# VectorE draws 12 tiles' scores instead of 8; maximum's product inside the fifth group's probes, masks ahead of draws, small steps between scaling and rounding

## The chip, the cores and the metric

The kernel runs on all 8 cores of one Trainium2 chip. Every core runs the same program on its own 512 rows of the result and exchanges nothing with the others. The metric is device microseconds of the slowest core.

## What is computed

A layer norm with a ReLU, then one graph attention layer in hyperbolic coordinates, then a residual sum. Cut to what matters here (N = 4096 nodes, 128 features):

```python
h = jnp.maximum(_layernorm(x, axis=-1), 0.0)
logx = logmap0(h, c)                 # per node: a length times the direction of h
Wx = logx[:, 1:] @ W_gcn
h_in = logmap0(proj(expmap0([0, Wx], c), c), c)
h = h_in @ W_att
e = h @ a_att[:F_] + (h @ a_att[F_:]).T
att = jax.nn.softmax(jnp.where(adj > 0, e, MASK_FILL), axis=1)
emb = proj(jax.nn.elu(att @ h), c)
out = expmap0(jax.nn.sigmoid(logmap0(emb, c)), c)
return x + out
```

The softmax runs over a row, so the row's own term `h @ a_att[:F_]` cancels and every node j has one weight exp(score j), whatever the row. The score of a node is one product of its features with a fixed vector. The attention is then one product of features, scaled by that weight, with the 0/1 matrix of edges.

## The kernel before

**Data.** The 4096 nodes lie in 32 tiles of 128 (partition = node). Eight groups of four tiles (GT = 4) drive the first stage, eight chunks of four tiles (CT = 4) the second. The scalar columns (lengths, scores, weights) are worked out in two batches, batch 0 for groups 0 to 3 and batch 1 for groups 4 to 7 (SPLIT = 4).

**First stage.** VectorE takes statistics of a tile (line 414), centres and clips it to `z` (line 418). ScalarE squares and sums `z` (line 282); for the last two tiles VectorE does this (line 695). TensorE transposes the four tiles of a group (line 869), ScalarE copies the transpose out of PSUM (`keep_zT`, line 292), and TensorE multiplies it by a matrix of 23 probe columns and one draw column (`probes`, lines 877 and 880). The probes serve only a guard that compares lengths at the end. The draw column holds the score vector. For groups below EXACT the product is fp32 with 24 columns (line 877); from EXACT on it is bf16 with the 23 probe columns alone (line 880), and the scores come from VectorE instead: `draws(t)` (line 425) multiplies a tile by the vector `v_b` and sums, one instruction and the reading of its accumulator per tile.

**Columns.** `lengths(b)` (lines 509 to 549) and `columns(b)` (from line 552) are chains of short VectorE instructions, interleaved by hand with longer work: they are Python generators, and each `next` lets out the instructions up to the next `yield`. ScalarE supplies their logarithms and exponentials: `seeds` (297, 298), `roots` (303, 304), `logarithms` (308, 309), `weights_of` (313). `columns(0)` needs the maximum score over all partitions: line 561 reduces, TensorE spreads it (line 904), line 566 reduces again to `negD`. Line 313 makes the weights `pp`, and VectorE makes `pw2` (575) and the scale `gs` (579).

**Second stage.** Per chunk n, ScalarE scales the four tiles (`full`, line 323) and rounds them to fp16 (`ghi`, line 326), together `high(n)`. VectorE makes the masks `mask` of the four tiles (`masks(t)`, line 604, edges times the weight's power of two) and the remainder `glo` (`low(n)`, line 595, which needs `ghi`). TensorE adds four products of `ghi` with masks (line 911, 128x512), then the sum products of the chunk before (line 917), then four products of `glo` with the same masks (line 911). So its order is high 0, low 0, high 1, sums 0, low 1, and so on: 64 products at line 911. The last chunk also has the sums of chunks 4 to 7. Then come the outputs (lines 954, 959) and an epilogue on VectorE and ScalarE.

**Order.** Every engine runs its instructions in the order written; semaphores join them. TensorE's order in the first stage is: transposes g, then probes g-1; the maximum's product stands after transposes 6, probes 6 ahead of transposes 7, and probes 7 inside chunk 4. ScalarE's order after the squares of group 6 is: `keep_zT(6)`, squares of tiles 28 and 29, weights 0, seeds 1, high 0, roots 1, high 1, logarithms 1, high 2, weights 1, high 3, `keep_zT(7)`, high 4 to 7. VectorE's order is in the diff. `Chain` objects (`step`, `col_step`) count the started instructions on a semaphore, and `end` waits for all started so far; `variances(b)` and `columns(b)` share the counter `column_step`. Edges arrive in eight transfers on POOL's queue, all issued early.

Of the kernel before, what the change touches and what calls it, by code (L numbers as in the profile page):

```python
# [20 lines left out]
P = 128  # L21
N = 4096
F = 128
TILES = N // P
# [14 lines left out]
SPLIT = 4  # L39
PARTS = (0, SPLIT, GROUPS)  # L40

EXACT = 6
DVE_SQUARES = 2
BUFFERS = 4

# [36 lines left out]
def layer(nc, x, adj, weights, out):  # L82
# [3 lines left out]
    with ctx:  # L86
# [185 lines left out]
        def _(act):  # L272
# [13 lines left out]
            def keep_zT(g):  # L286

                act.wait_ge(zT_made, g + 1)
                if g >= 2:
                    act.wait_ge(probed, g - 1)  # L290
                kept = zT if g < EXACT else zT16
                act.activation(kept[:, g % 2, :], pZT[g % 2][:, :], ACT.Copy).then_inc(zT_ready, 1)  # L292
# [18 lines left out]
            def weights_of(b):  # L311
                act.wait_ge(d_ready, b + 1)
                act.activation(pp[:, batch(b)], dd[:, batch(b)], ACT.Exp, bias=negD[:, :]).then_inc(p_ready, 1)

            def high(n):

                if n in PARTS:
                    act.wait_ge(g_ready, part(n) + 1)
                if n >= BUFFERS:
                    act.wait_ge(lo_ready, n - BUFFERS + 1)  # L320
                for k in range(CT):
                    t = n * CT + k
                    last = act.activation(full[:, n % BUFFERS, k, 1:F], z[:, t, 1:F], ACT.Copy, scale=gs[:, t:t + 1])  # L323
                last.then_inc(full_ready, 1)
                act.wait_ge(full_ready, n + 1)
                act.activation(ghi[:, n * CT:(n + 1) * CT, 1:F], full[:, n % BUFFERS, :, 1:F], ACT.Copy).then_inc(hi_ready, 1)  # L326

            for g in range(GROUPS - 1):
# [12 lines left out]
                if g == 1:  # L341
# [1 line left out]
                    act.wait_ge(w_in, 16)  # L343
                    act.activation(wsq_junk[:, :], wg_s[:, 1:1 + PROBES], ACT.Square,
                                   accum_out=wsq[:, :]).then_inc(wsq_ready, 1)
            keep_zT(GROUPS - 2)
            squares(range(TILES - GT, TILES - DVE_SQUARES))
            weights_of(0)
            seeds(1)
            high(0)  # L350
            roots(1)
            high(1)
            logarithms(1)
            high(2)
            weights_of(1)
            high(3)
            keep_zT(GROUPS - 1)
            for n in range(SPLIT, CHUNKS):
                high(n)

            for half in range(2):
                act.wait_ge(probed, (half + 1) * GROUPS // 2)
# [42 lines left out]
        def _(dve):  # L405
# [22 lines left out]
            def scores(b):  # L428
                if b:
                    own, drawn = slice(PARTS[1] * GT, EXACT * GT), slice(EXACT * GT, TILES)  # L430
                    dve.wait_ge(probed, GROUPS - 1)
                    dve.tensor_tensor(dd[:, own], c[:, own], pProbe[1][:, 0:(EXACT - SPLIT) * GT, DRAW], ALU.mult)
                    dve.wait_ge(draw_ready, 1)
                    return dve.tensor_tensor(dd[:, drawn], c[:, drawn], draw[:, :], ALU.mult)
                dve.wait_ge(probed, SPLIT)
                return dve.tensor_tensor(dd[:, batch(0)], c[:, batch(0)], pProbe[0][:, :, DRAW], ALU.mult)
# [43 lines left out]
            def variances(b):  # L480

                q = batch(b)
                dve.wait_ge(stats_ready, PARTS[b + 1])
                dve.tensor_scalar(t2[:, q], stats[:, q, 2], F * 1e-5, None, ALU.add)
                col_step.start(dve.tensor_tensor(t1[:, q], stats[:, q, 1], stats[:, q, 4], ALU.subtract))
                yield
                col_step.end()
                dve.tensor_tensor(t2[:, q], t2[:, q], stats[:, q, 5], ALU.add)
                col_step.start(dve.scalar_tensor_tensor(t1[:, q], t1[:, q], F / 4.0, t1[:, q], ALU.mult, ALU.mult))
                yield  # L490
                col_step.end()
                dve.tensor_tensor(sq[:, variance(b)], t1[:, q], t2[:, q], ALU.add).then_inc(variance_ready, 1)
                yield
# [130 lines left out]
            def mean(g, fill=()):  # L624

                q, fill = group(g), iter(fill)
                dve.wait_ge(stats_ready, g + 1)
                step.start(dve.tensor_tensor(nmean[:, q], stats[:, q, 1], stats[:, q, 4], ALU.add))
                for _ in range(GT // 2):
                    next(fill, None)  # L630
                step.end()
                dve.tensor_scalar(nmean[:, q], nmean[:, q], -0.5, None, ALU.mult).then_inc(mean_ready, 1)
                for _ in fill:
                    pass
                dve.wait_ge(mean_ready, g + 1)
# [50 lines left out]
                else:  # L686
                    run(centre_group(g))
            run(fronts[0])
            mean(GROUPS - 1, variances(1))
            between = columns(0)  # L690
            for _ in centre_group(GROUPS - 1):
                next(between, None)
            for t in range(TILES - DVE_SQUARES, TILES):
                dve.wait_ge(z_ready, t + 1)
                last = dve.tensor_tensor_reduce(zsq[:, t, 1:F], z[:, t, 1:F], z[:, t, 1:F], 1.0, 0.0,
                                                ALU.mult, ALU.add, s[:, t:t + 1])
                next(between, None)
            last.then_inc(dve_s_ready, 1)
            squared_lengths(1)
            dve.wait_ge(vb_ready, 1)  # L700
            for t in range(EXACT * GT, TILES):
                last = draws(t)
                if t >= EXACT * GT + 2:
                    next(between, None)
                if t >= TILES - GT:
                    next(fronts[1], None)
            last.then_inc(draw_ready, 1)
            run(between)
            for n in range(2):
                for t in range(n * CT, (n + 1) * CT):  # L710
                    masks(t)
                    next(fronts[1], None)
                low(n)
                next(fronts[1], None)
            run(fronts[1])
            between = columns(1)
            for n in range(2, SPLIT):
# [143 lines left out]
        def _(pe):  # L861
# [7 lines left out]
                    last = pe.transpose(pZT[g % 2][:, t * P:(t + 1) * P], z[:, g * GT + t, :], idf[:, :])  # L869
                last.then_inc(zT_made, 1)  # L870

            def probes(g):
                pe.wait_ge(zT_ready, g + 1)
                for k in range(GT):
                    t = g * GT + k
                    if g < EXACT:
                        last = pe.matmul(pProbe[t // (TILES // 2)][:, t % (TILES // 2), :], zT[:, g % 2, k * P:(k + 1) * P], probe[:, :],  # L877
                                         start=True, stop=True)
                    else:
                        last = pe.matmul(pProbe[1][:, t - TILES // 2, 0:PROBES], zT16[:, g % 2, k * P:(k + 1) * P],  # L880
                                         probe16[:, :], start=True, stop=True)
                last.then_inc(probed, 1)
# [12 lines left out]
            for g in range(2, GROUPS):  # L895
                if g == 3:
                    pe.wait_ge(wsq_ready, 1)
                    pe.matmul(pWsq, ones[:, :], wsq[:, :], start=True, stop=True).then_inc(wsq_made, 1)
                if g == GROUPS - 1:
                    probes(g - 1)  # L900
                transposes(g)
                if g == GROUPS - 2:
                    pe.wait_ge(max_ready, 1)
                    pe.matmul(pMax, ext[:, :].to_broadcast([P, P]), idf[:, :], start=True,
                              stop=True).then_inc(max_made, 1)
                if g < GROUPS - 1:
                    probes(g - 1)

            def neighbours(t, features, edges, start, stop):

# [10 lines left out]
            for n in range(CHUNKS):  # L921
                if n == SPLIT:
                    sum_of_all(n - 1)
                if n in PARTS:
                    pe.wait_ge(q0_ready, part(n) + 1)
                for t in range(n * CT, (n + 1) * CT):
                    pe.wait_ge(hi_ready, n + 1)
                    pe.wait_ge(masks_ready, t + 1)
                    neighbours(t, ghi[:, t, :], mask[:, t, :], True, False)
                if n == 1:  # L930
                    pe.wait_ge(q_stored, 1)
                if n == SPLIT:
                    probes(GROUPS - 1)
                if 0 < n < SPLIT:
                    sum_of_all(n - 1)
                pe.wait_ge(lo_ready, n + 1)
                if n == CHUNKS - 1:
                    pe.wait_ge(q_stored, 2)
                    for k in range(SPLIT, CHUNKS):
                        last = sum_of_all(k)  # L940
                    last.then_inc(mean_made, 1)
                for t in range(n * CT, (n + 1) * CT):
                    last = neighbours(t, glo[:, t, :], mask[:, t, :], False, True)
# [79 lines left out]
```

## Time and profile before

| | |
|---|---|
| time, median of 3 runs | 65.19 us (64.71 to 65.31) |
| profiled execution, its own time | 65.26 us |
| its span on the slowest core (core 5) | 63.5 us |
| spans of the 8 cores | 61.8 to 63.5 us |
| busy on core 5: TensorE, VectorE, ScalarE | 41.6, 48.2, 38.1 us |

The span runs from the core's first to its last instruction; the 1.8 us between it and the profiled execution's own time lie around it. A row of a timeline gives the start in us from the span's start, the time that the instruction (or a run of xN of them) took, engine, line and tiles, and in square brackets how long its engine stood idle before it and what released it. Instructions of one engine overlap a little, so the distance from one start to the next is what one costs its engine. TensorE's ends are modelled, its starts are what to read.

### The profile page before, as it was taken

How to read it: one execution, taken by the hardware profiler on the slowest of the kernel's cores; microseconds unless marked ns; L12 is line 12 of the kernel's file. 1: busy time of each engine (PE TensorE's matmuls, PEld its weight loads, DVE VectorE, ACT ScalarE, POOL GpSimd, SP SyncE). 2: the span in 40 equal slices, each digit the busy share in tenths (PEclk: the TensorE clock that was granted, in tenths of full speed). 3: DMA queues.
4: the chain of work that ended last, by engine and by line, in shares of the span. 5: the costliest groups of instructions: out<-in, count | busy, mean ns of one | idle time of the engine just before them, and what ended most of it. 6: DMA issues, size and time to landing. Idle time of an engine off the chain costs nothing.

```text
span 63.5 us, 1034 instructions; the slowest of 8 cores (61.8 to 63.5 us)
## 1 busy us (share of the span) xinstructions
PE 41.6 (66%) x248; PEld 29.9 (47%) x248; DVE 48.2 (76%) x262; ACT 38.1 (60%) x143; POOL 7.6 (12%) x21
## 2 busy tenths in 40 slices
PE   0038629699999999719999999999989500000000
PEld 0038529699999999503335545444747400000000
DVE  0086499999899976999969999999934797492900
ACT  2508229395499959579999999994040245941000
POOL 5000089900000000030000300000000000015000
PEclk9999999999999999999999999999999955555555
DMA  0797999899999999999999910000000000000040
GB/s 0 237 141 183 292 324 238 181 187 160 155 155 181 176 173 145 173 163 178 196 163 168 155 36 0 0 0 0 10 0 0 0 0 0 0 0 0 10 163 18
DMA packets 2888, 6.92 MB, mean 109 GB/s; under 512 B 320, under 2 KB 832, under 8 KB 2880
## 3 DMA queue, kind: packets, MB, share of 16 engines
q0 software_dynamic: 1152, 4.19, 41.3%
q1 hardware_dynamic: 1584, 2.49, 15.1%
q10 hardware_dynamic: 144, 0.13, 0.6%
q8 instruction: 4, 0.07, 0.4%
q14 instruction: 4, 0.03, 0.1%
HBM read 10.75 MB, written 0.26 MB: 173 GB/s over the span
## 4 chain that ended last, share of the span: by engine, by line
PE 51%; DVE 18%; ACT 10%; DMA 9%; issue 2%; POOL 2%; SPq 1%; DVEq 0%; ACTq 0%
PE bank L911 26%; PE bank L877 10%; DMA sb_xs<-x 9%; PE bank L869 8%; DVE sb_stats L414 4%; PE bank L917 2%; PE bank L954 2%; ACT sb_full L323 2%; PE bank L959 2%; ACT L385 2%; DVE sb_junk L789 2%; POOL sb_einv L263 2%; DVE sb_z L418 2%; DVE sb_h L425 1%; DVE sb_res L811 1%
## 5 line engine op out<-in xcount | busy, mean ns | idle before, releaser
L911 PE MATMUL bank<-sb_arena 128*128 128x512 bf16 x64 | 17.6, 428 | 1.7 <-ACT sb_arena L326 1.7
L282 ACT ACTIVATE sb_arena<-sb_z 128x127 f32<-128x127 f32 x30 | 8.8, 297 | 6.0 <-DVE sb_z L418 6.0
L877 PEld LDWEIGHTS bank<-sb_probe,sb_zT 128*128 128x128 f32 x48 | 11.0, 333 | 0.0
L911 PEld LDWEIGHTS bank<-sb_arena 128*128 128x128 f16 x64 | 6.2, 104 | 9.8 <-issue 4.7
L414 DVE BATCH_NORM_STATS2 sb_stats<-sb_xs 128x6 f32<-128x128 f32 x32 | 7.6, 282 | 4.2 <-DMA sb_xs<-x 4.2
L323 ACT ACTIVATE sb_full<-sb_z,sb_gs 128x127 f32<-128x127 f32 x32 | 10.1, 387 | 0.7 <-DVE sb_gs L579 0.7
L877 PE MATMUL bank<-sb_probe,sb_zT 128*128 128x24 f32 x48 | 10.4, 370 | 0.0
L869 PE MATMUL bank<-sb_idf,sb_z 128*128 128x128 f32 x32 | 8.8, 431 | 2.4 <-DVE sb_z L418 2.4
L604 DVE TENSOR_SCALAR sb_arena<-sb_raw,sb_pw 128x512 bf16<-128x512 bf16 x32 | 9.7, 349 | 0.0
L869 PEld LDWEIGHTS bank<-sb_idf,sb_z 128*128 128x128 f32 x32 | 6.5, 229 | 3.0 <-DVE sb_z L418 2.2
L418 DVE TENSOR_SCALAR sb_z<-sb_xs,sb_nmean 128x128 f32<-128x128 f32 x32 | 7.7, 283 | 0.1
L282 ACT ACTIVATION_READ_ACCUMULATOR sb_arena<-sb_z 128x1 f32 x30 | 5.7, 189 | 0.0
L595 DVE TENSOR_TENSOR sb_arena<-sb_full,sb_arena 128x508 f16<-128x508 f32 x8 | 5.5, 684 | 0.1
L247 POOL DMA_DIRECT2D sb_raw<-adj x8 | 4.5, 597 | 6.6 <-DMA sb_xs<-x 6.6
L326 ACT ACTIVATE sb_arena<-sb_full 128x508 f16<-128x508 f32 x8 | 5.0, 628 | 0.3
L292 ACT ACTIVATE sb_zT<-bank 128x512 f32<-128x512 f32 (+1 forms) x8 | 4.7, 589 | 0.7 <-PE bank L869 0.7
L263 POOL TENSOR_TENSOR sb_einv<-sb_s,sb_minus_half 128x4 f32<-128x4 f32 x1 | 1.1, 1145 | 21.2 <-DVE sb_s L792 21.2
L886 PE MATMUL bank<-sb_w_all 128*128 128x1 f32 x2 | 0.6, 347 | 4.2 <-DMA sb_w_all<-weights 4.2
L257 POOL CAST sb_iqp<-sb_iq 128x16 f16<-128x16 f32 x2 | 0.6, 302 | 21.8 <-DVE sb_iq L587 21.8
L917 PEld LDWEIGHTS bank<-sb_iqp,sb_arena 128*128 128x128 f16 x64 | 2.5, 98 | 1.5 <-issue 0.6
L374 ACT ACTIVATE sb_m<-sb_m 128x256 f32<-128x256 f32 x2 | 0.8, 417 | 3.0 <-DVE sb_m L761 3.0
L369 ACT ACTIVATE sb_aggS<-bank 128x256 f32<-128x256 f32 x2 | 0.7, 382 | 3.2 <-PE bank L911 3.2
(133 smaller groups left out, 58.0 us busy)
## 6 DMA issues: line engine op xcount, KB each, us to landing
sb_raw<-adj POOLq DMA_DIRECT2D x8, 512.0 KB, 17.4
sb_xs<-x SPq DMA_DIRECT2D x7, 256.0 KB, 8.4
sb_w_all<-weights SPq DMA_DIRECT2D x1, 257.0 KB, 2.9
out<-sb_res SPq DMA_DIRECT2D x2, 128.0 KB, 2.4
sb_xs<-x ACTq DMA_DIRECT2D x1, 128.0 KB, 2.8
sb_xs<-x SPq DMA_DIRECT2D x1, 128.0 KB, 2.6
```

What stands on the lines that cost most here:

```text
L247: pool.dma_start(raw[:, n * AT:(n + 1) * AT, :].rearrange("p t i -> p (t i)"), adj[n]).then_inc(adj_in[n], 16)
L282: last = act.activation(zsq[:, t, 1:F], z[:, t, 1:F], ACT.Square, accum_out=s[:, t:t + 1])
L292: act.activation(kept[:, g % 2, :], pZT[g % 2][:, :], ACT.Copy).then_inc(zT_ready, 1)
L323: last = act.activation(full[:, n % BUFFERS, k, 1:F], z[:, t, 1:F], ACT.Copy, scale=gs[:, t:t + 1])
L326: act.activation(ghi[:, n * CT:(n + 1) * CT, 1:F], full[:, n % BUFFERS, :, 1:F], ACT.Copy).then_inc(hi_ready, 1)
L414: return dve.bn_stats(stats[:, t, :], xs[:, t, :])
L418: dve.tensor_scalar(z[:, t, :], xs[:, t, :], nmean[:, t:t + 1], 0.0, ALU.add, ALU.max).then_inc(z_ready, 1)
L595: dve.tensor_tensor(glo[:, tiles, 1:F], full[:, n % BUFFERS, :, 1:F], ghi[:, tiles, 1:F], ALU.subtract).then_inc(lo_ready, 1)
L604: dve.tensor_scalar(mask[:, t, :], raw[:, t, :], 0.0, pw2[:, t:t + 1], ALU.is_gt, ALU.mult).then_inc(masks_ready, 1)
L869: last = pe.transpose(pZT[g % 2][:, t * P:(t + 1) * P], z[:, g * GT + t, :], idf[:, :])
L877: last = pe.matmul(pProbe[t // (TILES // 2)][:, t % (TILES // 2), :], zT[:, g % 2, k * P:(k + 1) * P], probe[:, :], start=True, stop=True)
L911: return pe.matmul(pAgg[:, :], features, edges, start=start and t == 0, stop=stop and t == TILES - 1)
```

## The change

`EXACT` goes from 6 to 5, so group 5 also gets its scores from VectorE (12 draws, not 8) and its probes in bf16. TensorE: the maximum's product stands between the second and third tile of probes 4; probes 6 move from ahead of transposes 7 into chunk 4. ScalarE: weights 0 stand ahead of the squares of tiles 28 and 29; `high` is split in `scale` and `round_high`, with seeds, roots and logarithms between the two; `keep_zT(6)` moves behind chunk 3. VectorE: the first steps of `columns(0)` are let out with `variances(1)`, centring and squares; four masks stand ahead of ten of the twelve draws; the squares' end and `squared_lengths(1)` are placed anew; the low part of chunk 0 stands behind all draws.

```diff
-EXACT = 6
+EXACT = 5
@@ ScalarE
-            def high(n):
+            def scale(n):
                 ...
                 last.then_inc(full_ready, 1)
+
+            def round_high(n):
+
                 act.wait_ge(full_ready, n + 1)
@@
-            keep_zT(GROUPS - 2)
+            weights_of(0)
             squares(range(TILES - GT, TILES - DVE_SQUARES))
-            weights_of(0)
+            scale(0)
             seeds(1)
-            high(0)
+            round_high(0)
+            scale(1)
             roots(1)
-            high(1)
+            round_high(1)
+            scale(2)
             logarithms(1)
-            high(2)
+            round_high(2)
             weights_of(1)
-            high(3)
-            keep_zT(GROUPS - 1)
-            for n in range(SPLIT, CHUNKS):
-                high(n)
+            for n in range(3, CHUNKS):
+                scale(n)
+                round_high(n)
+                if n == SPLIT - 1:
+                    keep_zT(GROUPS - 2)
+                    keep_zT(GROUPS - 1)
@@ VectorE
             run(fronts[0])
-            mean(GROUPS - 1, variances(1))
-            between = columns(0)
-            for _ in centre_group(GROUPS - 1):
-                next(between, None)
+            back = columns(0)
+            mean(GROUPS - 1, alternate(variances(1), back))
+            for t in range(TILES - GT, TILES):
+                centre(t)
+                if t % 2 == 0:
+                    next(back)
             for t in range(TILES - DVE_SQUARES, TILES):
                 ...
-                next(between, None)
             last.then_inc(dve_s_ready, 1)
+            next(back)
+            next(back)
+            dve.wait_ge(vb_ready, 1)
+            drawn = range(EXACT * GT, TILES)
+            draws(drawn[0])
+            next(back)
+            draws(drawn[1])
+            next(back)
+            masks(0)
+            run(back)
+            masks(1)
             squared_lengths(1)
-            dve.wait_ge(vb_ready, 1)
-            for t in range(EXACT * GT, TILES):
+            masks(2)
+            masks(3)
+            for t in drawn[2:]:
                 last = draws(t)
-                if t >= EXACT * GT + 2:
-                    next(between, None)
-                if t >= TILES - GT:
-                    next(fronts[1], None)
+                next(fronts[1], None)
             last.then_inc(draw_ready, 1)
-            run(between)
-            for n in range(2):
-                for t in range(n * CT, (n + 1) * CT):
-                    masks(t)
-                    next(fronts[1], None)
-                low(n)
+            low(0)
+            next(fronts[1], None)
+            for t in range(CT, 2 * CT):
+                masks(t)
                 next(fronts[1], None)
+            low(1)
@@ TensorE
+            def maximum():
+                pe.wait_ge(max_ready, 1)
+                pe.matmul(pMax, ext[:, :].to_broadcast([P, P]), idf[:, :], start=True,
+                          stop=True).then_inc(max_made, 1)
-            def probes(g):
+            def probes(g, halfway=None):
                 pe.wait_ge(zT_ready, g + 1)
                 for k in range(GT):
+                    if halfway and k == GT // 2:
+                        halfway()
@@
-                if g == GROUPS - 1:
-                    probes(g - 1)
                 transposes(g)
-                if g == GROUPS - 2:
-                    pe.wait_ge(max_ready, 1)
-                    pe.matmul(pMax, ...).then_inc(max_made, 1)
                 if g < GROUPS - 1:
-                    probes(g - 1)
+                    probes(g - 1, maximum if g == GROUPS - 3 else None)
@@
                 if n == SPLIT:
+                    probes(GROUPS - 2)
                     probes(GROUPS - 1)
```

## Rows read from the trace of the kernel before

**Rows 1.** The page: its span line, and TensorE's granted clock in 40 slices.
```profile
span 63.5 us, 1034 instructions; the slowest of 8 cores (61.8 to 63.5 us)
...
PEclk9999999999999999999999999999999955555555
```
**Rows 2.** The chain of waits, core 5: start, us, what; the second stage.
```profile
26.25 1.29 ACT sb_full L323 x4
27.56 0.64 ACT sb_arena L326
28.29 5.28 PE bank L911 x12
...
39.81 5.19 PE bank L911 x24
45.01 0.78 PE bank L917 x32
45.79 0.90 PE bank L911 x4
```
**Rows 3.** The timeline of TensorE, core 5, end of the first stage.
```profile
20.93 1.74 PE L877 MATMUL bank<-sb_probe,sb_zT 128*128 128x24 f32 x8
22.50 1.09 PE L869 MATMUL bank<-sb_idf,sb_z 128*128 128x128 f32 x4
23.39 0.63 PE L904 MATMUL bank<-sb_idf,sb_ext 128*128 128x128 f32 x2
...
25.38 0.27 PE L880 MATMUL bank<-sb_probe,sb_zT 128*128 128x23 bf16 x4
25.50 1.09 PE L869 MATMUL bank<-sb_idf,sb_z 128*128 128x128 f32 x4
```
**Rows 4.** The timeline of VectorE, core 5, up to the draws.
```profile
21.61 0.18 DVE L485 TENSOR_TENSOR sb_t<-sb_stats 128x16 f32<-128x16 f32 x1
21.83 0.19 DVE L488 TENSOR_TENSOR sb_t<-sb_t,sb_stats 128x16 f32<-128x16 f32 x1
...
22.70 0.17 DVE L561 TENSOR_REDUCE sb_ext<-sb_dd 128x1 f32<-128x16 f32 x1
...
24.06 0.29 DVE L566 TENSOR_REDUCE sb_negD<-bank 128x1 f32<-128x128 f32 x1 [0.59 <-PE bank L904]
24.27 0.28 DVE L695 CUSTOM_DVE_ANT_0 sb_arena<-sb_z 128x127 f32<-128x127 f32 x1
```
**Rows 5.** The same timeline, from the draws to the first low part, and masks later.
```profile
25.04 0.29 DVE L425 CUSTOM_DVE_ANT_0 sb_h<-sb_z,sb_v_b 128x127 f32<-128x127 f32 x1
25.25 0.08 DVE L425 DVE_READ_ACCUMULATOR2_ANT sb_draw<- 128x1 f32 x1
25.25 0.29 DVE L425 CUSTOM_DVE_ANT_0 sb_h<-sb_z,sb_v_b 128x127 f32<-128x127 f32 x1
...
26.04 0.17 DVE L579 SCALAR_TENSOR_TENSOR sb_gs<-sb_qq,sb_c 128x16 f32<-128x16 f32 x1
26.13 0.17 DVE L581 TENSOR_SCALAR sb_q<-sb_qq 128x16 f32<-128x16 f32 x1
...
28.93 0.68 DVE L595 TENSOR_TENSOR sb_arena<-sb_full,sb_arena 128x508 f16<-128x508 f32 x1
```
**Rows 6.** The timeline of ScalarE, core 5.
```profile
24.70 0.30 ACT L313 ACTIVATE sb_pp<-sb_dd,sb_negD 128x16 f32<-128x16 f32 x1
...
28.52 0.22 ACT L303 ACTIVATE sb_root<-sb_rr 128x16 f32<-128x16 f32 x1 [0.34 <-DVE sb_rr L527]
28.77 0.22 ACT L304 ACTIVATE sb_root<-sb_root 128x16 f32<-128x16 f32 x1
28.89 1.27 ACT L323 ACTIVATE sb_full<-sb_z,sb_gs 128x127 f32<-128x127 f32 x4
...
42.19 0.63 ACT L326 ACTIVATE sb_arena<-sb_full 128x508 f16<-128x508 f32 x1
```
**Rows 7.** The timeline of weight loads, core 5, at the first low part.
```profile
29.66 0.10 PEld L911 LDWEIGHTS bank<-sb_arena 128*128 128x128 f16 x1 [0.42 <-DVE sb_arena L595]
```
**Rows 8.** The table of cores: span and mean granted clock of the fastest core.
```profile
core 4: 61.8 us, clock 0.913
```
**Rows 9.** The chain of waits of core 4: the first products at line 911.
```profile
28.13 3.73 PE bank L911 x11
```

More of the change, by code:

```diff
@@ L430, in scores @@
                     own, drawn = slice(PARTS[1] * GT, EXACT * GT), slice(EXACT * GT, TILES)
-                    dve.wait_ge(probed, GROUPS - 1)
+                    dve.wait_ge(probed, GROUPS - 2)
                     dve.tensor_tensor(dd[:, own], c[:, own], pProbe[1][:, 0:(EXACT - SPLIT) * GT, DRAW], ALU.mult)
@@ L898, in _ @@
                     pe.matmul(pWsq, ones[:, :], wsq[:, :], start=True, stop=True).then_inc(wsq_made, 1)
-                if g == GROUPS - 1:
-                    probes(g - 1)
                 transposes(g)
-                if g == GROUPS - 2:
-                    pe.wait_ge(max_ready, 1)
-                    pe.matmul(pMax, ext[:, :].to_broadcast([P, P]), idf[:, :], start=True,
-                              stop=True).then_inc(max_made, 1)
                 if g < GROUPS - 1:
-                    probes(g - 1)
+                    probes(g - 1, maximum if g == GROUPS - 3 else None)
             def neighbours(t, features, edges, start, stop):
```

## The prediction

> **What bounds the kernel now.** I read the page first, then the chain of waits, then the timelines of the four engines around the place where the chain changes engine. The chain shows that from 28.29 us on TensorE sets the end: three blocks of products at line 911 with little between them, then the outputs and the epilogue [rows 2]. The reader should see two rates in it. The first 12 products take 5.28 us, 0.43 us each (512 columns at 1.2 GHz); 24 later ones take 5.19 us, 0.216 us each (2.4 GHz) [rows 2]. The page's line of the granted clock reads 9 all along up there [rows 1]; the distance between products contradicts it for the first ones, so I take the level from the distances. What TensorE did before: it stood idle from the end of the last transposes, 25.50 + 0.92 = 26.4 us, to 28.29 [rows 2, 3], and all before that were fp32 products of few columns and transposes.
>
> How long the slow level lasts differs by core. Core 5 (span 63.5) has all of its first 12 at 0.43; with the next one I count 13. On core 4 (span 61.8) the first 11 took 3.73 us [rows 9]: n x 0.427 + (11 - n) x 0.216 = 3.73 gives n = 6.4. The difference of 6.6 products x 0.211 = 1.4 us is most of the 1.7 us between the two spans [rows 1, 8]. So the slowest core is one on which the level rises late, and I make the sum for that one.
>
> What releases the first product is ScalarE: four scalings and a rounding, 26.25 to 28.20 [rows 2], which wait for `gs` of VectorE (line 579 at 26.04) [rows 5]. Later ScalarE is ahead: its last rounding ends at 42.19 + 0.63 = 42.82 [rows 6], and TensorE reaches that chunk four products before the end of the block of 24, at 45.00 - 0.87 = 44.1. That is 1.3 us of slack: TensorE can gain no more than that before ScalarE binds.
>
> **The change, step by step. (1) The maximum.** Up to line 485 at 21.61 nothing moves on VectorE. Then the score product goes between (0.09, as between line 579 and 581 [rows 5]), line 488 waits for it on the shared counter (0.22 from start to start as between 485 and 488 [rows 4]): 21.61 + 0.09 + 0.22 = 21.92; line 489 at 22.0; line 561 waits again, 22.2, result at 22.4. Before, it started at 22.70 [rows 4]. TensorE is then in probes 4, which began at 20.93; its first half ends at 20.93 + 0.78 = 21.7 [rows 3] and it stands idle 0.7 us until 22.4. The product takes 0.63, so line 566 starts at about 23.1, not 24.06 [rows 4]. The idle 0.59 there goes.
>
> What is queued behind that wait on TensorE is the other half of probes 4 (to 23.8), transposes 6 (0.89, to 24.7 [rows 3]), probes 5 and transposes 7. Probes 5 become bf16: 0.12 instead of 1.57, both start to start, in the first and the fourth row of [rows 3]. So transposes 7 end at about 25.8, before the first product of line 911. All this is hidden; it costs nothing as long as that product comes later.
>
> **(2) The weights.** Line 313 no longer waits behind a copy and two squares: it starts at 23.4, when `negD` is out, not 24.70 [rows 6], and is done by 23.7. VectorE gets there later: 23.1 + 0.21 for line 566 (start to start as from 566 to 695 [rows 4]) + 0.2 for one centring + 2 x 0.29 for the squares = 24.05. Two short steps (0.17) and one draw (0.21, from two starts 25.04 and 25.25 [rows 5]) give line 579 at 24.42. Before: 26.04. Gain 1.62.
>
> **(3) ScalarE.** Scaling from 24.6 takes 1.29 [rows 2], to 25.9. The pair of seeds now lies between scaling and rounding, on the path: 0.37, as the pair at 28.52 costs up to the next start at 28.89 [rows 6]. Rounding 0.64 [rows 2]: done at 26.85, first product of line 911 at 26.93 instead of 28.29. Gain 1.36. It is for free that roots and logarithms lie there too; chunks 1 and 2 have slack.
>
> **(4) The low part, the step that takes it back.** TensorE needs low 0 right after the four products of high 0. Before, VectorE came from line 579 (26.04) to line 595 (28.93) in 2.89 us, with 4 draws among that [rows 5]. Now there are 11 (one ahead of the masks, ten behind): 7 x 0.21 = 1.47 more, and two more short steps (squared lengths, and the first step behind the roots), 0.17. So line 595 starts at 24.42 + 2.89 + 1.64 = 28.95: the same time as before. The 1.62 us gained in step 2 are all spent on the draws (four new ones, and those that stood ahead of `gs`). TensorE's four products last 4 x 0.427 = 1.71, to 28.64, and it waits until 28.95 + 0.68 + 0.04 = 29.67, idle 1.03 us. Before, the loads of low 0 were released at 29.66 [rows 7] and its first product came after four at 0.427, at 30.0. So low 0 is 0.33 us earlier, no more.
>
> **(5) The clock.** The products after that run at the slow level until it rises. If the second run has to earn it anew, because the first was short and broken off, the slowest core has 4 + 13 products at 1.2 GHz, not 13: 4 x 0.211 = 0.84 more. If the level rises at the same moment as before, 0.33 us of earlier start at the slow level is worth 0.33 / 0.427 x 0.216 = 0.17. If it rises as long after the very first product as before (1.36 earlier), it takes 0.33 + 2.4 x 0.211 = 0.84 off. These three are the bounds. I take the first: core 5's own 1.9 us of idling ahead of line 911, and 12 slow products after it, say that the level does not come quickly after a pause [rows 2, 3].
>
> The Trainium skill ("TensorE: Matmul & The Clock Gate", What's actually happening) says that the throttled state is the default and sustained activity releases it, and its section HAM oscillation that bursts with waits between them can stay cold. By that rule the pause of step 4 costs the 0.84, by no rule of the clock it would cost nothing; the two rates in rows 2 agree with the page's two levels.
>
> **(6) The rest.** Probes 6 enter chunk 4 on the path: 0.12 [rows 3]. `keep_zT(6)` costs ScalarE half a microsecond ahead of chunk 4, taken from the slack of 1.3 us and from its own gain; the weights of batch 1 now wait for VectorE's scores, which come about when they did, since VectorE has as much to do by then (it loses 0.59 us of idling and gains four draws, 0.84). Edges: masks 0 come at 24.9, and the transfers were all issued by 12 us; masks 28 come at most a microsecond earlier than before. The outputs and the epilogue are unchanged.
>
> **Sum**, slowest core: -0.33 + 0.84 + 0.12 = +0.63 us. Against the profiled execution's own 65.26 that is 65.9; its time lies 0.07 above the median of the runs, so 65.8.
>
> **The rivals.** A, the forecast: the pause makes the clock start over. 45%, 65.8; its own range 65.4 to 66.2.
> B: the pause is bridged or the rise is bound to something else, and it comes at about the same moment. -0.17 + 0.12: 65.1 to 65.2. For it: core 4 rose after 6 products, so a rise does not always want a long run [rows 9]. 25%.
> C, the other side: the rise follows the first product, 1.36 us earlier. -0.84 + 0.12 = -0.7: 64.5. It decides if TensorE's slow products after the pause are 7 or fewer on the slowest core. Against it: the pause. 16%.
> D, slower still: VectorE's step behind the roots (line 532) stands ahead of low 0. The roots on ScalarE wait for line 527 (about 28.0) and the scalings of chunk 1 (26.4 + 1.6 = 28.0), and are out near 28.6; line 532 comes at 28.9. From 0.3 us of lateness on, every further bit is added to the pause. With 0.4 more the end is 66.2 to 66.4. 14%.
>
> **How the numbers follow.** About 1% (0.65 us) can be told from no change. Below 64.5: half of C and the tail of B, 0.16. Above 65.85: a little under half of A, nearly all of D, 0.34. Between: 0.50. The range 64.6 to 66.4 takes B, A, D and the upper half of C.
>
> **What would show it.** Step 1: line 566 near 23.1 with no long idle ahead. Step 3: the first product of line 911 near 26.9. Step 4: line 595 first at 28.9 to 29.0 and an idle of about 1 us in TensorE behind four products. Step 5: 15 or more products at 0.43 us on the slowest core. Wrong if low 0 comes well before 28.6, or if the slow products are 13 or fewer.

## The result: 1.0% slower, and the profile after

The changed kernel takes 65.64 us (median of 7 runs, 65.42 to 66.61), the kernel before 64.97 us (7 runs, 64.70 to 65.31). The ratio is 1.0099, 95% interval 1.0055 to 1.0142. The ratio leaves out the profiled execution, 66.61 us, which took over 1.5% longer than the fastest of the seven. In time the ratio is 0.64 us (64.97 x 0.0099); the forecast sum was 0.63.

On the slowest core of the profiled execution, 5, the weights landed late (the chain starts with a transfer of 5.30 us for `w_all`), and everything after came some 1.0 us later than on core 7 (first product of the second stage at 27.91 and 26.88). I therefore read core 7, whose span went from 62.9 to 63.8 us. Before the change its first stage lay within 0.1 us of that of core 5, on which the forecast was made (`gs` at 26.10 and 26.04). This is the timeline of VectorE on core 7, after:

```profile
22.16 0.17 DVE L568 TENSOR_REDUCE sb_ext<-sb_dd 128x1 f32<-128x16 f32 x1
...
23.22 0.29 DVE L573 TENSOR_REDUCE sb_negD<-bank 128x1 f32<-128x128 f32 x1
...
24.40 0.17 DVE L586 SCALAR_TENSOR_TENSOR sb_gs<-sb_qq,sb_c 128x16 f32<-128x16 f32 x1
...
28.84 0.17 DVE L539 TENSOR_TENSOR sb_zz<-sb_tm,sb_root 128x16 f32<-128x16 f32 x1
28.93 0.68 DVE L602 TENSOR_TENSOR sb_arena<-sb_full,sb_arena 128x508 f16<-128x508 f32 x1
```

They answer to the rows of lines 561, 566, 579 and 595 in [rows 4, 5]. The maximum's reduction starts at 23.22 and no longer at 24.06, and the idle time ahead of it is gone. The scale `gs` comes at 24.40 instead of 26.04. And the first low part comes at 28.93, as on core 5 before (28.99 on core 7 before). The timeline of ScalarE, same core:

```profile
23.54 0.31 ACT L313 ACTIVATE sb_pp<-sb_dd,sb_negD 128x16 f32<-128x16 f32 x1 [0.67 <-DVE sb_negD L573]
24.61 1.28 ACT L323 ACTIVATE sb_full<-sb_z,sb_gs 128x127 f32<-128x127 f32 x4 [0.17 <-DVE sb_gs L586]
25.79 0.21 ACT L297 ACTIVATE sb_inv<-sb_sq 128x32 f32<-128x32 f32 x1
...
26.17 0.61 ACT L329 ACTIVATE sb_arena<-sb_full 128x508 f16<-128x508 f32 x1
```

And that of TensorE, same core, over the second stage:

```profile
26.88 1.87 PE L928 MATMUL bank<-sb_arena 128*128 128x512 bf16 x4 [1.06 <-issue]
29.66 3.59 PE L928 MATMUL bank<-sb_arena 128*128 128x512 bf16 x8 [0.92 <-DVE sb_arena L602]
33.05 0.40 PE L934 MATMUL bank<-sb_iqp,sb_arena 128*128 128x2 f16 x8
33.31 2.67 PE L928 MATMUL bank<-sb_arena 128*128 128x512 bf16 x8
35.81 0.34 PE L934 MATMUL bank<-sb_iqp,sb_arena 128*128 128x2 f16 x8
36.02 1.89 PE L928 MATMUL bank<-sb_arena 128*128 128x512 bf16 x8
```

Four products start at 26.88. Then comes a pause of 0.92 us that VectorE's low part ends, then eight products at 0.427 us each, then eight from 33.31 to 35.81. For these, n x 0.427 + (8 - n) x 0.216 = 2.50 gives n = 3.7. So about 16 products ran at 1.2 GHz ("slow" below), four ahead of the pause and 12 behind it. On the same core before it was 12 in all:

```profile
28.34 5.28 PE L911 MATMUL bank<-sb_arena 128*128 128x512 bf16 x12 [1.68 <-ACT sb_arena L326]
33.41 0.39 PE L917 MATMUL bank<-sb_iqp,sb_arena 128*128 128x2 f16 x8
33.66 1.89 PE L911 MATMUL bank<-sb_arena 128*128 128x512 bf16 x8
```

Its next eight, 33.66 to 35.38, are all at 0.216. The other cores show the same: by the distances between starts, 7 to 13 products were slow on the eight cores before, and after it was the four ahead of the pause and 7 to 12 behind it. The end of the last product moves from 46.56 to 47.09, by 0.53 us; the chains of waits of core 7, before and after, show the end and that the epilogue behind only carries it on (59.36 and 59.90 for the last results):

```profile
45.66 0.90 PE bank L911 x4
...
59.36 0.79 DVE sb_res L811 x3
```
```profile
46.19 0.90 PE bank L928 x4
...
59.90 0.78 DVE sb_res L827 x3
```

### The profile page after: what moved, and what is told of

Read it like the earlier page. It is cut to its first block, busy times and chain, and to the rows that moved or that the text cites. A ratio compares the mean times of both kernels' runs of the same rounds, so it can differ in the third digit from the quotient of the medians.

```text
span 64.8 us, 1034 instructions; the slowest of 8 cores (62.4 to 64.8 us)
## 1 busy us (share of the span) xinstructions
PE 41.0 (63%) x244; PEld 28.6 (44%) x244; DVE 49.1 (76%) x270; ACT 37.8 (58%) x143; POOL 7.6 (12%) x21
## 4 chain that ended last, share of the span: by engine, by line
DVE 39%; PE 35%; DMA 8%; ACT 6%; issue 3%; POOL 2%; SPq 1%; DVEq 0%; ACTq 0%
PE bank L928 24%; DMA sb_w_all<-weights 8%; DVE sb_stats L421 8%; DVE sb_z L425 7%; PE bank L934 2%; PE bank L972 2%; PE bank L977 2%; ACT L392 2%; DVE sb_junk L805 2%; POOL sb_einv L263 2%; PE bank L885 1%; DVE sb_arena L611 1%; DVE sb_e L432 1%; PE bank L890 1%; DVE sb_res L827 1%
## 5 line engine op out<-in xcount | busy, mean ns | idle before, releaser
L928 PE MATMUL bank<-sb_arena 128*128 128x512 bf16 x64 | 18.5, 440 | 2.0 <-issue 1.1
L900 PEld LDWEIGHTS bank<-sb_probe,sb_zT 128*128 128x128 f32 x40 | 9.3, 334 | 0.0
L900 PE MATMUL bank<-sb_probe,sb_zT 128*128 128x24 f32 x40 | 8.7, 366 | 0.0
L263 POOL TENSOR_TENSOR sb_einv<-sb_s,sb_minus_half 128x4 f32<-128x4 f32 x1 | 1.1, 1143 | 22.2 <-DVE sb_s L808 22.2
L909 PEld LDWEIGHTS bank<-sb_w_all 128*128 128x128 f32 x2 | 0.5, 310 | 6.6 <-issue 6.6
```

Of the source, the lines that this page charges most:

```text
L928: return pe.matmul(pAgg[:, :], features, edges, start=start and t == 0, stop=stop and t == TILES - 1)
```

## Experiments

All ratios are to the kernel before, timed on the same chip in the same session (65.46, 65.53 and 65.52 us in the three sessions). Line numbers beyond 880 shift a little from kernel to kernel; the products are those at 928 or its neighbour (911 in kernels built on the one before). In the expectations A and B mean what they mean in the prediction; C and D are named anew in each.

### The low part earlier

```diff
             for t in drawn[2:]:
                 last = draws(t)
                 next(fronts[1], None)
+                if t == drawn[7]:
+                    low(0)
             last.then_inc(draw_ready, 1)
-            low(0)
```

> The changed kernel with the low part of chunk 0 placed behind the eighth draw, not behind the twelfth. TensorE's four first products end 1.7 us after their start; the low part is then ready about 0.1 us later, so the pause of 0.9 us is gone. Theory A (the slow stretch of TensorE has to be earned by unbroken products, so a pause makes it start over): the whole second stage moves with the first product, 1.36 us earlier than in the kernel before, less 0.12 for the probes: 63.7 us, 1.9 us below the changed kernel, with 13 or fewer products at 0.43 us on the slowest core. Rival B (the rise comes at its own moment, the pause costs only itself): earlier products are slow ones, worth half: 64.4 us. Rival C (the pause is not what costs, ScalarE is): no change against the changed kernel, 65.6 us.

Measured: 64.59 us, ratio 0.9898 (0.9840 to 0.9955). No change in how much work there is, only one instruction moved over four draws, and the loss of 1.0% is a gain of 1.0%. The rival C of this expectation falls. On the slowest core the fifth product starts 0.63 us after the fourth in place of 0.43, so 0.2 us is left of the pause (the record of the first product is missing; it stands 0.38 ahead of the eleven):

```profile
27.64 5.08 PE L929 MATMUL bank<-sb_arena 128*128 128x512 bf16 x11 [1.44 <-ACT sb_arena L329]
32.52 0.40 PE L935 MATMUL bank<-sb_iqp,sb_arena 128*128 128x2 f16 x8
```

4.88 us for eleven products, less the 0.2, gives 10.9 at 1.2 GHz, so all 12 were slow. The gain is 0.67 us, not the 1.24 of theory A, and close to the 0.57 that rival B's price gives. This run alone does not tell A from B. What it does show is a new limit. The chain of waits no longer runs through TensorE's products, on this core and on the seven others. It runs from the second weights through ScalarE's scalings and roundings to the last rounding, then through VectorE's last low part and the guard, to the sum column that the first output product (line 967) waits for:

```profile
32.76 0.31 ACT sb_pp L313
33.07 1.17 ACT sb_full L323 x4
...
42.52 0.64 ACT sb_arena L329
43.17 0.69 DVE sb_arena L602
...
45.96 0.19 DVE sb_any_bad L628
46.27 0.38 PE bank L967 x2
```

Whatever TensorE gains beyond that limit does not show in the time.

### Filling the pause

```diff
+                if n == 0:
+                    for t in range(2):
+                        pe.matmul(bank[6][:, :], ghi[:, t, :], mask[:, t, :], start=True, stop=True)
```

> The changed kernel with two more products of line 928's kind (128x512, into a bank that nobody reads) in TensorE's pause; nothing is left out. The start of the low part's products does not move. Theory A: the pause shrinks from 0.9 to under 0.2 us, the slow stretch is no longer broken, about 7 slow products remain after it on the slowest core instead of 13: 0.7 us below the kernel before, 64.3 us. Rival B (the rise comes at its own moment): nothing to gain, 65.6 us. Rival C (a break of any length restarts it): 65.6 us as well, with 12 slow products behind the small rest of the pause.

Measured: 64.69 us, ratio 0.9906 (0.9872 to 0.9940), against 1.0099 without the two useless products. The timeline of TensorE on its slowest core (x3 is four with the record of the first missing, 0.38 ahead):

```profile
27.66 1.49 PE L928 MATMUL bank<-sb_arena 128*128 128x512 bf16 x3 [1.44 <-ACT sb_arena L329]
28.94 1.06 PE L949 MATMUL bank<-sb_arena 128*128 128x512 bf16 x2
30.07 2.47 PE L928 MATMUL bank<-sb_arena 128*128 128x512 bf16 x8
32.38 0.34 PE L934 MATMUL bank<-sb_iqp,sb_arena 128*128 128x2 f16 x8
```

The low part's products still start 2.8 us behind the first product (30.07 less 27.28), as in the changed kernel (29.66 less 26.88). But the eight from 30.07 to 32.38 hold only 2.8 at 1.2 GHz, where the changed kernel had 12 behind the pause; on the eight cores it is none to five, against 7 to 12. This decides against rival B, in which nothing could be gained, and against rival C (a break of any length). With the low part where it was, only the level of the clock differs, so the pause costs mostly through the clock. The time is 0.62 us below the kernel before, with 0.7 forecast, but the agreement is partly luck: on all eight cores the chain runs through ScalarE and the guard as in the last experiment, so the time does not show all that the clock gave.

### Eight draws in the new order

```diff
-EXACT = 5
+EXACT = 6
```

> The changed kernel with EXACT = 6 again: eight draws, group 5's scores by TensorE in fp32. VectorE has four draws (0.84 us) less ahead of the low part, TensorE 1.45 us more ahead of its first product, which then starts about 27.1 us instead of 26.9. Theory A: the low part is ready with the fourth product, no pause; the second stage moves by 1.2 us against the kernel before: 63.9 us. Rival B: half of that, 64.5 us. Rival C (the draws are hidden, order alone matters): as the changed kernel, 65.6 us.

Measured: 64.33 us, ratio 0.9863 (0.9809 to 0.9918). So the order without the four further draws gains 0.9 us, and the draws turn this into a loss. On the slowest core the products follow the transposes directly:

```profile
26.57 1.09 PE L885 MATMUL bank<-sb_idf,sb_z 128*128 128x128 f32 x4
27.46 5.15 PE L928 MATMUL bank<-sb_arena 128*128 128x512 bf16 x12
```

The first product comes at 27.46 (0.36 later than forecast, TensorE's fp32 probes are now ahead of it), there is no pause, and 4.98 us for 12 gives 11.3 at 1.2 GHz. The end of the chain is ScalarE and the guard again, on all eight cores.

### The low part later

```diff
             last.then_inc(draw_ready, 1)
-            low(0)
-            next(fronts[1], None)
             for t in range(CT, 2 * CT):
                 masks(t)
                 next(fronts[1], None)
+                if t == CT + 1:
+                    low(0)
+                    next(fronts[1], None)
```

> The changed kernel with two masks of chunk 1 ahead of the low part of chunk 0: the pause grows from 0.9 to 1.45 us, the first product stays. Theory A: the slow stretch starts over later by as much, so the time rises by the whole 0.5 us: 66.15 us. Rival B (rise at its own moment): slow products are lost at half price, 65.9 us. Rival C (TensorE has slack): no change, 65.6 us.

Measured: 66.84 us, ratio 1.0234 (1.0176 to 1.0291).

```profile
27.07 1.86 PE L929 MATMUL bank<-sb_arena 128*128 128x512 bf16 x4 [1.06 <-issue]
30.54 3.59 PE L929 MATMUL bank<-sb_arena 128*128 128x512 bf16 x8 [1.61 <-DVE sb_arena L602]
```

The pause grew by 0.69 us, from 0.92 to 1.61, and the time by 0.9 us (1.0234 - 1.0099 = 0.0135 of 65.5). Against the changed kernel timed again in the last session (1.0125) it is 0.7 us. That is the full price or more, not half of it. Rival B had half and C none.

### Filling the idle time of the kernel before

```diff
+            pe.wait_ge(adj_in[0], 16)
+            for t in range(4):
+                pe.matmul(bank[6][:, :], raw[:, t % AT, 0:P], raw[:, t % AT, :], start=True, stop=True)
             for n in range(CHUNKS):
```

> The kernel before, with four more products of 128x512 bf16 (of edges with edges, into a bank that nobody reads) in TensorE's idle 1.9 us ahead of the second stage; nothing else moves and nothing is left out. Theory A (the slow stretch is earned off by unbroken products, whatever they are): four of the 13 slow products of the slowest core are now spent on work that nobody waits for, 4 x 0.211 = 0.8 us below the kernel before. Rival B (the rise comes at its own moment, or is bound to what is really needed): no change. If A, the first product of line 911 stays at 28.3 us.

Measured: 65.03 us, ratio 0.9934 (0.9900 to 0.9969). Right in kind, half in size: on the slowest core 12 products took 3.55 us, which is 4.5 at 1.2 GHz where there were 12 or 13. But then TensorE waited for masks and roundings, and on seven of the eight cores the chain ends through ScalarE and the guard. The first product came at 27.9 to 29.0 us by core, not at 28.3; on the slowest core, 2, the scale `gs` already came late, at 26.75:

```profile
27.09 1.91 PE L923 MATMUL bank<-sb_raw 128*128 128x512 bf16 x4
28.99 3.71 PE L911 MATMUL bank<-sb_arena 128*128 128x512 bf16 x12
32.54 0.34 PE L917 MATMUL bank<-sb_iqp,sb_arena 128*128 128x2 f16 x8
32.74 1.61 PE L911 MATMUL bank<-sb_arena 128*128 128x512 bf16 x6
34.58 0.80 PE L911 MATMUL bank<-sb_arena 128*128 128x512 bf16 x2 [0.23 <-DVE sb_arena L604]
```

### ScalarE's copies moved, without and with filling

```diff
             round_high(2)
+            keep_zT(GROUPS - 2)
+            keep_zT(GROUPS - 1)
             weights_of(1)
```

(and out of the loop of chunk 3), on top of the early low part; the second kernel adds two products as above ahead of the second stage.

> The low part of chunk 0 behind the eighth draw, as before, and the two copies of transposes 6 and 7 put into ScalarE's wait of 1.2 us ahead of the second weights, not behind chunk 3. In the run with the early low part alone TensorE waited for ScalarE's roundings in chunks 5 to 7 and, at the end, for line 762. If these waits are what kept it at 0.87 us below the kernel before instead of 1.24, they go, and this one is 1.2 us below. If not, it stays at 0.9.

> The same as the one with the copies moved, and two more products of 128x512 bf16 (edges with edges, into a bank that nobody reads) ahead of the first product, in TensorE's idle 1.4 us. Theory A: two slow products less behind them, 0.4 us more: 1.6 us below the kernel before, unless VectorE's low parts or ScalarE bind first. Rival B: as without them.

Measured: 64.59 us, ratio 0.9870 (0.9817 to 0.9924), and 64.84 us, ratio 0.9882 (0.9820 to 0.9943). The first is below what the early low part alone gave, but not clear of it (0.9898). The chain runs through TensorE's products again on all eight cores, so the copies did hold ScalarE up; but what that is worth in time is not shown, and why it is not the whole 1.2 us stays open. The second refutes the expectation of 0.4 us more. TensorE's timeline on its slowest core says why:

```profile
25.65 0.76 PE L940 MATMUL bank<-sb_raw 128*128 128x512 bf16 x2
26.92 1.02 PE L928 MATMUL bank<-sb_arena 128*128 128x512 bf16 x4 [0.51 <-issue]
28.77 1.04 PE L928 MATMUL bank<-sb_arena 128*128 128x512 bf16 x4 [0.83 <-DVE sb_arena L601]
30.26 1.46 PE L928 MATMUL bank<-sb_arena 128*128 128x512 bf16 x4 [0.45 <-DVE sb_arena L610]
```

On this core no product of the stage is slow (none to four on the eight cores), and TensorE waits for VectorE's low part and masks instead. The clock is no longer the bound here; VectorE is.

### The best version: eight draws, new order, copies moved

The new order with `EXACT = 6` and the two copies in ScalarE's wait.

> EXACT = 6 in the changed order (it was 0.9 us below the kernel before), with the two copies moved into ScalarE's wait. Its trace showed TensorE in chunks 5 to 7 without waits, so little should change: 0.9 to 1.1 us below the kernel before.

Measured: 64.10 us, ratio 0.9813 (0.9756 to 0.9869). The best of all, 1.2 us below the kernel before and clear of it; against eight draws with the copies where they were (0.9863) the intervals overlap.

### Twelve draws in the old order

```diff
-EXACT = 6
+EXACT = 5
```

> The kernel before with EXACT = 5 alone: twelve draws in the old order. The scale and the first product stay where they are (28.3 us), the low part comes four draws (0.84 us) later, 0.5 us behind the fourth product. Theory A (a pause makes the slow stretch start over): 0.5 for the pause and up to 0.84 for the four slow products that count no more, so 0.5 to 1.3 us above the kernel before. Rival B (rise at its own moment): 0.25 us above. Rival C (the draws are hidden; TensorE has 1.45 us less to do): at or below the kernel before.

Measured: 66.06 us, ratio 1.0107 (1.0051 to 1.0162). Within the numbers of A, but not by its mechanism, so it is no evidence for A. In the old order the masks stand behind all draws, and the first product itself waited for them, on core 3 until 29.40, with no pause in the twelve that follow:

```profile
29.40 5.28 PE L911 MATMUL bank<-sb_arena 128*128 128x512 bf16 x12 [3.55 <-DVE sb_arena L604]
```

I had overlooked the masks: the whole second stage came later. What it does show is that the draws are not hidden in the old order either.

### Small steps behind the rounding

```diff
-            seeds(1)
             round_high(0)
+            seeds(1)
             scale(1)
-            roots(1)
             round_high(1)
+            roots(1)
             scale(2)
-            logarithms(1)
             round_high(2)
+            logarithms(1)
```

> The changed kernel with seeds, roots and logarithms behind the rounding of their chunk again, as in the kernel before. The first product comes 0.37 us earlier. VectorE's line 516 waits for the seeds, so the low part of chunk 0 comes up to 0.4 us later and the pause grows by up to 0.8. Theory A: only the low part's time counts: 0.2 to 0.4 us above the changed kernel. Rival D (the slow stretch is counted from the first product): 0.1 to 0.3 us below it.

> The changed kernel again, as the yardstick of these runs on the same chip: 1.0% above the kernel before, 0.65 us. By all theories the same.

Measured: 66.70 us, ratio 1.0212 (1.0163 to 1.0261), and for the changed kernel again 66.20 us, ratio 1.0125 (1.0073 to 1.0177). A second trace of the changed kernel has 11 to 17 slow products by core, the first 11 to 16. With the steps behind the rounding, the first product comes earlier against the scale and the time still rises, by 0.0087 x 65.5 = 0.57 us. On core 4, the slowest, line 516 of VectorE waited 0.48 us for the seeds, and the pause is 1.73 us (the first product's record is missing):

```profile
27.24 1.49 PE L928 MATMUL bank<-sb_arena 128*128 128x512 bf16 x3 [1.20 <-ACT sb_arena L329]
30.46 3.60 PE L928 MATMUL bank<-sb_arena 128*128 128x512 bf16 x8 [1.73 <-DVE sb_arena L602]
```

A slow stretch counted from the first product (D of this expectation, C of the prediction) would have made it faster; this rival falls. It also shows what that part of the change is worth: the small steps between scaling and rounding help, though they lie on the path of the first product.

## Why the prediction was right, and where it was off

**Steps 1 to 3** hold to within 0.1 us on core 7: line 568 at 22.16 (22.2 forecast), 573 at 23.22 (23.1), 586 at 24.40 (24.42), the first product at 26.88 (26.93). The terms of step 2 for the squares add up to 24.09 and not to the 24.05 written there; the row says 24.04.

**Step 4**, the one that carries the sum: the first low part at 28.93 (28.95), its products at 29.66 (29.67), the pause 0.92 us (1.03). The gain of 1.6 us was really spent on draws. Moving one instruction over four of them turned the sign of the change.

**Step 5**, the price of the pause: 16 slow products (17 forecast), 12 before (13 forecast). The difference of four is as forecast, by the trace of this core. That the clock is the cause, and not the waiting alone, is shown by the filled pause: same low part, 9 slow products fewer, 1.9% less time. On core 4 before, the record of the first product is missing as well, so the level rose there after 7 products, not 6.4; nothing in the sum hangs on it.

**Step 6**: the probes in chunk 4 add 0.10 (0.19 for two groups, 0.09 for one before), not 0.12. The step saw 1.3 us of slack on ScalarE. For this change the slack was enough, but it was mis-sized, about twice too large. It was counted to the moment when TensorE needs the last rounding; behind that rounding VectorE still has the last low part, the guard and the sum column. On core 5 before:

```profile
45.82 0.16 DVE L745 TENSOR_REDUCE sb_mcol<-bank 128x1 f32<-128x2 f32 x1
46.60 0.38 PE L948 MATMUL bank<-sb_W,sb_mcol 128*1 128x128 f32 x2
```

The column is done at 45.98 and the output product starts at 46.60, so the slack is 0.6 us. And ScalarE's path did not get shorter: it now stands idle for 1.24 us ahead of the second weights, and on core 7 its last rounding starts at 42.12, before at 42.21. Hidden here, this is in the way as soon as the pause is gone.

**Rivals.** B is decided by the filled pause and by the longer one, C by the 16 slow products and by the small steps put back. D did not occur: line 539 follows its draw without a wait. On core 7 the last product ends 0.53 us later, 0.1 less than forecast. That the medians agree with the sum to 0.01 us is luck: core 7 has 16 slow products in one trace of the changed kernel and 11 in the other, and each is worth 0.21 us. What holds is the kind and the rough size of the term: the slowest cores have 16 and 17, and 13 before.

**What missed** were expectations of later kernels. Without the pause I counted with 1.2 us or more and got 0.6 to 0.9: ScalarE and the guard behind it bind next (see step 6), and with the copies moved and fillers ahead of the stage, VectorE's low part and masks. And I forgot that in the old order the masks wait behind the draws.

## What to carry to other kernels

When a consumer alternates between two producers, an earlier first input is worth nothing unless the second comes earlier as well: here ScalarE's part came 1.4 us earlier and VectorE's at the same time. Look what work the reordering has put ahead of the second input, and move that input over it. While TensorE is still slow, a pause can cost more than its length: here 0.92 us of it brought four more slow products, 0.84 us. A few useless products in it can be cheaper than idling, until another engine is the bound. And count an engine's slack down to everything that waits behind it, not only to its next reader.

## What the runs showed of the hardware

How many products of the second stage run at 1.2 GHz was not fixed: 7 to 13 by core before, 11 to 17 in the two traces of the changed kernel. A pause of 0.92 us behind four slow products was followed by 7 to 13 more; with 0.2 us left of it (the early low part) the cores had 6 to 14 slow products in all, about as before, and with two useless products in it none to five behind it. With four useless bf16 products ahead of the kernel before, 4.5 slow ones were left on the slowest core, and with two put directly behind the fp32 transposes of the changed order none to four by core, although on the slowest core 0.5 us of idling lay between.

The fp32 products and transposes of the first stage did not raise the level. In the kernel with eight draws in the new order nothing but the fp32 transposes stands directly ahead of the first bf16 product (26.57 and 27.46 us), and yet at least the first four products on each core were 0.43 us apart, and on core 7 the first 11. That two useless products are enough I had not expected, and no run here tells what exactly the chip counts.
